# Eight state products, then eight kernel products, in each 128-step block of a linear recurrence

**Profile.** The page is one execution under the profiler, slowest core; times in us unless marked ns, Lnnn a source line. Parts: engine busy times, 40 slices in busy tenths (PEclk is TensorE's granted clock), DMA queues, the critical chain, the costliest instruction groups (busy, mean ns, idle before and its releaser), DMA issues.

```text
span 210.0 us, 2998 instructions; the slowest of 8 cores (205.9 to 210.0 us)
## 1 busy us (share of the span) xinstructions
PE 186.1 (89%) x1050; PEld 139.2 (66%) x1050; DVE 122.9 (59%) x254; ACT 101.8 (48%) x170; POOL 82.3 (39%) x80
## 2 busy tenths in 40 slices
PE   4769996899561799999999699999999999999994
PEld 2248864587440796866566577688665888888883
DVE  3579799999996179999971244455323216113211
ACT  0576998699799408393927422711242122221100
POOL 6894867857002673395920205710021027100000
PEclk9996999699955589696999889999999999999999
DMA  4938700055899000304399000300000001000111
GB/s 115 261 86 197 245 5 2 0 179 146 114 110 80 2 0 0 105 0 63 72 122 92 6 3 0 101 3 0 0 3 0 0 0 50 0 5 0 50 50 50
DMA packets 23967, 12.15 MB, mean 58 GB/s; under 512 B 17360, under 2 KB 22800, under 8 KB 23952
## 3 DMA queue, kind: packets, MB, share of 16 engines
q1 hardware_dynamic: 23952, 11.96, 31.9%
HBM read 7.24 MB, written 1.05 MB: 39 GB/s over the span
## 4 chain that ended last, share of the span: by engine, by line
PE 56%; DVE 15%; DMA 12%; SPq 7%; issue 4%; ACT 3%; POOL 1%; DVEq 0%; ACTq 0%
DMA TFK<-tf_all 8%; PE ps_a L1445 5%; DMA TFK<-wi_t 4%; SPq L359 4%; PE ps_a L1375 3%; PE ps_t L1445 2%; PE ps_k L1445 2%; SPq L367 2%; PE ps_k L1375 2%; PE ps_t L1272 2%; PE ps_t L1375 2%; DVE tf_all L1110 2%; PE ps_k L1272 2%; DVE yw L973 2%; PE ps_k L1276 2%
## 5 line engine op out<-in xcount | busy, mean ns | idle before, releaser
L515 POOL TENSOR_TENSOR uz<-yw,uz 128x512 f32<-128x512 f32 x8 | 11.2, 1404 | 28.9 <-DVE yw L973 27.5
L1272 PE MATMUL ps_a<-xrh,w_hi 128*128 128x512 f32 (+1 forms) x28 | 11.4, 407 | 3.7 <-DVE bc L1017 2.1
L1272 PE MATMUL ps_k<-xrh,w_hi 128*128 128x512 f32 x26 | 11.1, 429 | 1.8 <-DVE w_lo L922 1.8
L1375 PE MATMUL ps_t<-TFK,SFK 128*128 128x128 f32 x32 | 6.4, 364 | 6.1 <-DMA TFK<-tf_all 6.1
L1273 PE MATMUL ps_a<-xrh,w_lo 128*128 128x512 f32 (+1 forms) x28 | 11.1, 395 | 0.0
L611 ACT ACTIVATE rows<-ps_k,b,w 128x512 f32<-128x512 f32 x9 | 6.8, 771 | 8.2 <-PE ps_o L1352 5.7
L444 POOL TENSOR_SCALAR res<-rows,mv,row_scale 128x256 f32<-128x256 f32 x8 | 10.5, 1322 | 0.0
L1375 PEld LDWEIGHTS ps_t<-TFK,SFK 128*128 128x128 f32 x32 | 6.1, 280 | 6.5 <-DMA TFK<-tf_all 6.5
L739 ACT ACT_TABLE_LOAD x8 | 10.3, 1283 | 0.1
L1272 PE MATMUL ps_t<-xrh,w_hi 128*128 128x512 f32 x24 | 10.3, 430 | 0.0
L1273 PE MATMUL ps_k<-xrh,w_lo 128*128 128x512 f32 x26 | 10.3, 395 | 0.0
(11 more groups left out here) (290 smaller groups left out, 524.7 us busy)
## 6 DMA issues: line engine op xcount, KB each, us to landing
rows<-wgu_t SPq DMA_DIRECT2D x1, 1408.0 KB, 7.5
rows<-x SPq DMA_DIRECT2D x4, 256.0 KB, 2.8
TFK<-wi_t SPq DMA_DIRECT2D x1, 1024.0 KB, 8.3
SFK<-SF SPq DMA_DIRECT2D x16, 64.0 KB, 3.4
TFK<-tf_all SPq DMA_DIRECT2D x4, 256.0 KB, 5.6
rows<-x SPq DMA_DIRECT2D x2, 512.0 KB, 3.9
wd<-wd_t SPq DMA_DIRECT2D x1, 768.0 KB, 7.0
TFK<-tf_all SPq DMA_DIRECT2D x4, 192.0 KB, 7.9
```

The costliest lines, as they stand in the source:

```text
L515: pool_tt(zs[b][:, :, at], yw[:, w % 2], zs[b][:, :, at], ALU.mult).then_inc(ev["yg_done"][b], 1)
L1272: mm(ps[rows_out, :], w_hi[:, k, at], xrh[:, k], start=(k == 0), stop=False)
L1375: ins = mm(ps[:, W * k:W * (k + 1)], SFK[:, 4 * i + k, w], TFK[:, 4 * i + k, w], start=True, stop=True)
```

**Starting point.**

- median time: 212.65 us
- the profiled execution: its time / its span: 211.94 us / 210.0 us (slowest core)
- spans of the eight cores: 205.9 to 210.0 us
- mean granted TensorE clock by core: 0.919 to 0.951
- TensorE matmul busy: 186.1 us (89%)
- TensorE weight load busy: 139.2 us (66%)
- VectorE / ScalarE / GpSimd busy: 59% / 48% / 39%
- chain that ended last: TensorE 56%, VectorE 15%, DMA 12%

**Computes.**

```python
def step(carry, inp):
    w, ys = carry
    dt_t, B_t, C_t, u_t = inp
    S = 1.0 / (1.0 + dt_t[:, :, None] ** 2 * A[None])
    ...
    w = Sb * (w - dtb * Ab * ys + dtb * Bu)
    ys = ys + dtb * w
    o = jnp.einsum('bhdn,bn->bhd', ys, C_t)
    return ((w, ys), o)
_, ys = jax.lax.scan(step, init, xs)
ys = ys.transpose(1, 0, 2, 3) + D[None, None, :, None] * u
out = ys.reshape(b, l, D_INNER) * jax.nn.silu(z)
return out @ out_proj_w.T
```

**Patch.** All state products of a window come first, then all kernel products. The flag `start`, which clears the accumulation, is set at the state products of the first pair alone, where it was set at those of all pairs. The products, their operands and where they land are the same, and the first window, which has no state products, keeps its order and flags.

```diff
                 ps = wait_free(eng, f"O{w}", b)
+                if w > 0:
+
+                    for p in range(CT):
+                        for e in range(2):
+                            mm(ps[DH * e:DH * (e + 1), W * p:W * (p + 1)],
+                               z[:, (w - 1) % 2, P * p + DH * e:P * p + DH * (e + 1)],
+                               TFK[0:2 * NS, 2 * p + e, w], start=(p == 0), stop=False, skip_group_check=True)
                 for p in range(CT):
-                    cols = slice(W * p, W * (p + 1))
-                    if w > 0:
-
-                        for e in range(2):
-                            mm(ps[DH * e:DH * (e + 1), cols], z[:, (w - 1) % 2, P * p + DH * e:P * p + DH * (e + 1)],
-                               TFK[0:2 * NS, 2 * p + e, w], start=True, stop=False, skip_group_check=True)
                     for e in range(2):
-                        rows = slice(DH * e, DH * (e + 1))
-                        ins = mm(ps[rows, cols], ut[:, w % 2, P * p + DH * e:P * p + DH * (e + 1)], KT[:, w % 2, 2 * p + e],
+                        ins = mm(ps[DH * e:DH * (e + 1), W * p:W * (p + 1)],
+                                 ut[:, w % 2, P * p + DH * e:P * p + DH * (e + 1)], KT[:, w % 2, 2 * p + e],
                                  start=(w == 0), stop=True, skip_group_check=True)
                 fills(ins, f"O{w}", b)
```

**Estimate beforehand.** TensorE was taken to bound the kernel where the change acts; three windows of the second sequence saving 0.88 us each take 2.6 us from 212.65 us, giving 210.0 us, likeliest between 208.7 and 211.4 us.

**Outcome.** Run time went down by 0.98%.

| | before | after |
|---|---|---|
| median of twelve runs each | 216.75 us | 209.8 us |
| median of the runs behind the ratio (six, eight) | 211.5 us | 209.6 us |
| profiled execution: time / span | 211.94 / 210.0 us | 209.72 / 207.9 us |
| spans of the eight cores | 205.9 to 210.0 us | 203.9 to 207.9 us |
| TensorE matmul busy | 186.1 us (89%) | 178.0 us (86%) |

The kernel after takes 0.9902 of the time of the kernel before (95% interval 0.9865 to 0.9938), about 2.1 us less. The ratio is the number to go by and leaves out ten runs: four of those after (217.4 to 217.9 us), in which two cores had a mean granted clock of 0.83 to 0.85, and six of those before (220.9 to 223.7 us).

The account below looks back on a forecast made before the run.

Parts of the forecast that it names:

- Where it acts: Second sequence's three windows with state products: TensorE alone holds the chain there; in the first sequence VectorE is busy.
- The price of a switch: In each window with state products: 0.146 us per change of form, six fewer save 0.88 us, 2.93 to about 2.05 us.
- The flags: In the state products of a window: the clearing flags cost nothing that could be seen.
- The sum: Three windows of the second sequence, standing in the chain, save 0.88 us each, 2.6 us together.
- That it is all kept, and that the first sequence counts for nothing: What follows the second sequence's windows moves with their end, keeping 2.6 us; the first sequence's three windows count for nothing.
- The predicted time: Whole kernel: 212.65 us less 2.6 us gives 210.0 us.
- The way to the slower side: Behind each of the three denser windows the granted clock falls, losing about 1.2 us each, ending at 213.6 us.

**Why the prediction was right in its mechanism and a little high in what is kept.**

The main cause of the gain is that TensorE changes form less often. In a window (128 steps of one sequence) TensorE alternated between state products of 32 rows and kernel products of 128 rows, eight changes of form in all, and each kept the next weight loads waiting: 0.17 us between loads, which costs 0.146 us of the 0.366 us that a group of four records took. The change leaves two, and a window falls from 2.93 to 2.04 us. Three runs single this out. With only the clearing flags changed and the old order kept, a window stayed at 2.93 us. With the state products made of 128 rows too and the old order and flags kept, it fell to 1.90 us. With four changes of form it took 2.73 us at a mean granted clock of 0.81, where 32 records at 0.066 us and four switches at 0.157 us, the prices at that clock, make 2.74 us. The Trainium skill says in TensorEngine Tiling (Array Packing), Key Properties, that changing the tiling mode drains the engine; the trace agrees, with 0.17 us between loads at each change between the two forms. Not every change shows such a stop: behind products of 128 rows and 32 columns the loads of 128 by 128 follow after 0.09 us.

Point by point:

- **Where it acts.** It was said that TensorE alone is the chain in the second sequence, and that the windows of the first are hidden behind VectorE. Right as to the gain: with the new order in the second sequence alone the kernel took 0.986 of the time before (0.9801 to 0.9918), with it in the first alone 1.0034 (0.9998 to 1.0069).
- **The price of a switch.** 0.146 us was worked out from a run of 16 records against a group of four, so six fewer would save 0.88 us in a window. Measured: 2.93 - 2.04 = 0.89 us.
- **The flags.** No cost was forecast, and none was found.
- **The sum.** 3 x 0.88 = 2.6 us were to be saved behind the wait for the second sequence's features. Cores whose clock held took 90.6 us there before and 87.95 us after, 2.65 us less.
- **That it is all kept, and that the first sequence counts for nothing.** This step failed. It was argued that all that follows the windows moves with them, and nothing was counted for the first sequence. Done sooner there, TensorE idles longer before the DMA of the second sequence's time features lands: 1.96 to 2.64 us before, 2.88 to 3.45 us on seven cores of eight after. Behind that wait, or already in it, the granted clock fell from the 2.4 GHz level to 1.2 GHz for a while on five cores after the change and on three before it, and the kernel-matrix products there took 6.3 to 7.4 us in place of 4.75. On the eighth core after, the clock fell earlier, and the last window of the first sequence took 3.81 us at a mean of 0.50. On the mean of the eight cores 2.18 us were saved from the end of the wait to the end of the kernel, not 2.65, and nothing ahead of it (47.78 us before, 47.91 us after, from the first sequence's kernel matrices to the second's). With TensorE kept busy through the wait by 14 matmuls whose results are overwritten, no core lost anything behind it: 4.65 to 4.75 us on all eight. That idling brings the fall about is shown by this; that the change itself makes it more frequent rests on one profiled execution of each kernel. In all traces, on cores with a mean granted clock above 0.9, the clock fell at this wait on 10 of the 15 cores that idled longer than any did before the change, on 6 of the 23 that idled less, and on none of the eight that were kept busy. That this loss is what is missing from the time of the slowest core is not shown: in both profiled executions the clock fell on the slowest core, which saved 92.31 - 89.54 = 2.77 us behind the wait and came to its end 0.67 us later than before.
- **The predicted time.** 210.0 us against 209.8 us, the median of twelve runs. That they lie so close is luck. The base of 212.65 us, a median of three runs, was about 1.1 us above the median of the runs behind the ratio (211.5 us) and 4.1 us below the median of twelve (216.75 us). The saving, forecast as 2.6 us, came out as about 2.1 us by the ratio.
- **The way to the slower side.** It had the clock falling behind each denser window, as where the 16 records behind the first window with state products took 1.92 us in place of 1.08. That shows 0.84 us, not the 1.2 us at which each fall was priced. After the change such a group took 1.08 us behind this window on all eight cores, and of the 48 windows with state products (six on each core) all took 2.04 us but two in the first sequence: 3.81 us on core 0, where the clock was down ahead of the window, and 2.53 us on core 7. From the first output product of the second sequence on the mean granted clock was 1.00. The loss that was traced, 1.5 to 2.7 us a core, stands at an idle stretch and not behind a dense one.

**What to carry to other kernels.**

Where small matmuls of different shapes alternate, compare one group's start-to-start time with what as many records take inside a long run of either shape: the difference is the price of the switch, and sorting the products by shape inside a PSUM bank leaves two switches of eight. Count the gain only for the stretches in which TensorE is the chain. Where it is not, the time saved becomes a longer wait, and a longer wait can cost clock behind it, so look at the granted clock around the next long wait. A few matmuls into a bank that is overwritten anyway held it up here, but on the one core that had no wait left they put the work behind them off by 3.13 us.

**What was not expected of the hardware.**

- A state product of 32 rows goes at the pace of a kernel product of 128 rows (0.36 against 0.37 us a group, 1.02 us for 16 either way), and made of 128 rows it makes the window shorter (1.90 against 2.93 us), because no form changes.
- The switch costs nearly the same at the lower mean clock: 0.157 us at 0.81 against 0.146 us at 1.00, while a record goes from 0.055 to 0.066 us.
- On three of the five cores where the clock fell after the change it was still granted in full through the wait and fell only behind it; on the other two it fell before the wait ended (means of 0.80 and 0.97 in it). It does not go by the length of the wait alone: a core that had waited 1.96 us lost 1.6 us, one that had waited 3.45 us lost nothing.
